# The second mixture of experts summed into a running total instead of being gathered at the end

## The chip, the core and the metric

The kernel runs on one core of one Trainium2 chip. The time is device microseconds of one execution; the time before is 2389.68 us, the median of three runs (2387.06 to 2390.26). The engines are named as in the profile: PE (TensorE, the matmuls), PEld (its weight loads), DVE (VectorE), ACT (ScalarE), POOL (GpSimd, which also issues indirect DMAs), SP (SyncE, which issues most other DMAs).

## What is computed

Four layers on x [2048, 512], each added to x: graph attention, a mixture of experts, a product with the symmetric normalised adjacency, and a second mixture. The change concerns the last. Each token goes to its two best of 8 experts, at most CAP = 512 tokens to one expert, the earlier tokens first:

```
logits = xf @ Wr + br
topv, topi = jax.lax.top_k(logits, K)
gates = jax.nn.softmax(topv, axis=-1)
...
keep = (sel > 0) & (rank < cap)
...
xg = xpad[buf]
h = jax.nn.gelu(jnp.einsum('ecd,edh->ech', xg, W1) + b1[:, None, :], approximate=False)
out = jnp.einsum('ech,ehd->ecd', h, W2) + b2[:, None, :]
weighted = out * w[..., None]
final = jnp.zeros((N + 1, C), xf.dtype).at[buf.reshape(-1)].add(weighted.reshape(-1, C))
...
x = x + final
```

## The kernel before

The stages run one after the other, each a block of instruction streams, one stream for each engine, with semaphores between them; a block ends when all engines are through. The order in a stream is the order of the code.

`attention` (from line 498) fills the tables that later stages scatter into with zeros, from SyncE's stream, ahead of the rows `attn_s_row` of heads 2 to 15. `route` (line 846) scores the tokens, ranks them in their experts, and lets GpSimd scatter the normalised rows into the table `sent1` at `put_at` (`dispatch`, line 1074), slot e * 512 + rank; with `spill` SyncE also writes the rows of x to DRAM (`x3`). VectorE leaves the slots in `get_from` and the weights, zero for a token that found no place, in `weight`.

`experts_mlp` (line 1498) goes through the eight experts. An expert's weights come in eight chunks of 1 MB, W1 in chunks 0 to 3 and W2 in chunks 4 to 7, into four buffers `raw`; SyncE issues a chunk when the buffer's last content has been split (`w_low`). ScalarE rounds a chunk to `w_hi`, VectorE makes the rest `w_lo` (`w_part`; wN stands for the split of chunk N). For the up part TensorE does three matmuls for each product (high by high, high by low, low by high) into `h_ps`, ScalarE applies the gelu and rounds to `h_hi`, VectorE makes `h_lo`. The down part adds into four banks `y_ps[s]`, one for each 128 rows; one matmul group of a chunk goes over the four m, and inside over the four s. At the end of an expert VectorE adds the bias row `b2_row`, which GpSimd fetches for each expert (`finish`, line 1697), and SyncE stores the 512 rows into `back1` (`store`, line 1542). In the loop over experts the store stands behind the next expert's chunks 0 to 3 and ahead of its chunk 4. TensorE, ScalarE and VectorE work on expert e + 1 while the tail of expert e is finished. While expert 0 starts, SyncE also loads x back from `x3` (`x_back`).

`combine_out` (line 1106) follows when `experts_mlp` is over: GpSimd gathers 32 times 128 rows from `back1` at `get_from`, VectorE multiplies each by its weight and adds it to x (`add_rows`, line 1094), and SyncE stores the sums in six pieces.

In the names of the rows `moe_` is `experts_mlp`, `get_y` a gathered tile of `combine_out`, `one_seq` the tile of x there, `sent` the table that is scattered into, `sym_y` the same gathers after the first mixture.

## Time and profile before

| | us |
|---|---|
| median of three runs | 2389.68 |
| the profiled execution, its own time | 2393.24 |
| its span, first to last instruction | 2391.6 |
| PE busy | 1977.8 (83%) |
| DVE busy | 1353.9 (57%) |
| ACT busy | 1053.9 (44%) |
| POOL busy | 528.0 (22%) |
| attention, about | 190 to 710 |
| second mixture: its experts | 1594 to 2331 |
| `combine_out` | 2337 to 2391.6 |

The profile is of one execution, so the parts below are read against its span of 2391.6 us. A share of busy time is a mean over all stages; for one change the stage that it touches is read by itself, in the table of stretches and in the timelines.

### The profile page before, as it was taken

How to read it: one execution, taken by the hardware profiler on the slowest of the kernel's cores; microseconds unless marked ns; L12 is line 12 of the kernel's file. 1: busy time of each engine (PE TensorE's matmuls, PEld its weight loads, DVE VectorE, ACT ScalarE, POOL GpSimd, SP SyncE). 2: the span in 40 equal slices, each digit the busy share in tenths (PEclk: the TensorE clock that was granted, in tenths of full speed). 3: DMA queues.
4: the chain of work that ended last, by engine and by line, in shares of the span. 5: the costliest groups of instructions: out<-in, count | busy, mean ns of one | idle time of the engine just before them, and what ended most of it. 6: DMA issues, size and time to landing. Idle time of an engine off the chain costs nothing. (4 is left out here: it accounts for less than half of the span.)

```text
span 2391.6 us, 40088 instructions
## 1 busy us (share of the span) xinstructions
PE 1977.8 (83%) x16165; PEld 1731.8 (72%) x16165; DVE 1353.9 (57%) x1687; ACT 1053.9 (44%) x1050; POOL 528.0 (22%) x365
## 2 busy tenths in 40 slices
PE   4584999999988519999935989729999999999990
PEld 4574999999986219999934878418888888888870
DVE  2667899999968617777669121533334324334323
ACT  4228888888803215555412033215435435435420
POOL 3263455544411050000055500140000000000005
PEclk7696999999999859999968999869999999999995
DMA  7608311110002076777565422245324324324307
GB/s 273 246 0 321 114 38 38 38 38 38 20 22 72 2 284 218 246 251 254 190 220 194 158 75 66 95 168 195 114 83 156 115 89 149 116 95 145 113 15 228
DMA packets 143803, 316.37 MB, mean 132 GB/s; under 512 B 10367, under 2 KB 34047, under 8 KB 139568
## 3 DMA queue, kind: packets, MB, share of 16 engines
q1 hardware_dynamic: 132800, 282.36, 33.5%
q0 software_dynamic: 10880, 32.20, 4.5%
q8 instruction: 98, 1.61, 0.3%
q14 instruction: 25, 0.20, 0.0%
HBM read 243.40 MB, written 74.58 MB: 133 GB/s over the span
## 5 line engine op out<-in xcount | busy, mean ns | idle before, releaser
L687 PE MATMUL attn_acc<-attn_parts,attn_mask 128*128 128x198 bf16 (+1 forms) x4096 | 470.3, 231 | 56.2 <-DVE attn_mask L626 37.6
L687 PEld LDWEIGHTS attn_acc<-attn_parts,attn_mask 128*128 128x128 fp8e4 x4096 | 392.8, 100 | 60.1 <-issue 58.0
L584 ACT ACTIVATE attn_mask<-attn_s_row,gat_big_s 128x2048 fp8e4<-128x2048 f32 x208 | 395.1, 1987 | 72.1 <-PE attn_acc L689 58.4
L689 PE MATMUL attn_acc<-attn_parts,gat_adj 128*128 128x99 bf16 x2048 | 286.8, 213 | 0.0
L1685 DVE TENSOR_TENSOR moe_w_lo<-moe_raw,moe_w_hi 128x2048 fp32r<-128x2048 f32 x64 | 146.7, 2293 | 232.8 <-ACT moe_w_hi L1642 232.8
L1642 ACT CAST moe_w_hi<-moe_raw 128x2048 fp32r<-128x2048 f32 x64 | 122.1, 1908 | 221.1 <-PE moe_y_ps L1613 192.0
L689 PEld LDWEIGHTS attn_acc<-attn_parts,gat_adj 128*128 128x128 fp8e4 x2048 | 205.2, 100 | 0.0
L319 PE MATMUL moe_h_ps<-moe_x_hi,moe_w_hi 128*128 128x512 f32 x512 | 199.3, 389 | 1.6 <-DVE moe_x_lo L1690 1.6
L1613 PE MATMUL moe_y_ps<-moe_w_hi,moe_h_hi 128*128 128x512 f32 x512 | 200.0, 391 | 0.0
L1613 PE MATMUL moe_y_ps<-moe_w_hi,moe_h_lo 128*128 128x512 f32 x512 | 199.3, 389 | 0.0
L1613 PE MATMUL moe_y_ps<-moe_w_lo,moe_h_hi 128*128 128x512 f32 x512 | 199.2, 389 | 0.0
L321 PE MATMUL moe_h_ps<-moe_x_hi,moe_w_lo 128*128 128x512 f32 x512 | 199.2, 389 | 0.0
L320 PE MATMUL moe_h_ps<-moe_x_lo,moe_w_hi 128*128 128x512 f32 x512 | 199.2, 389 | 0.0
L689 PE MATMUL attn_acc<-attn_parts,attn_below 128*128 128x99 bf16 x2048 | 194.7, 209 | 0.0
L689 PEld LDWEIGHTS attn_acc<-attn_parts,attn_below 128*128 128x128 fp8e4 x2048 | 187.2, 96 | 0.0
L626 DVE TENSOR_TENSOR attn_mask<-attn_mask,gat_adj 128x2048 int32<-128x2048 int32 x64 | 170.1, 2658 | 17.6 <-ACT attn_mask L584 15.6
L1695 DVE TENSOR_TENSOR moe_h_lo<-moe_hf,moe_h_hi 128x512 fp32r<-128x512 f32 x128 | 87.7, 689 | 149.9 <-ACT moe_h_hi L1657 149.9
L1488 PE MATMUL sym_acc<-diffuse_z_hi,sym_s 128*128 128x512 f32 x256 | 105.0, 410 | 62.1 <-DVE diffuse_z_lo L1428 61.2
L1729 POOL DMA_DIRECT2D moe_b_row<-in_L_ffn_b_dram x8 | 4.4, 550 | 656.6 <-DVE moe_y L1702 650.3
L1654 ACT ACTIVATE moe_hf<-moe_h_ps,moe_b_col 128x512 f32<-128x512 f32 x128 | 88.0, 688 | 116.6 <-PE moe_h_ps L321 116.3
L1078 POOL DMA_INDIRECT sent<-one_seq,all_put_at x64 | 64.6, 1009 | 255.7 <-DVE all_put_at L1041 171.2
L319 PEld LDWEIGHTS moe_h_ps<-moe_x_hi,moe_w_hi 128*128 128x128 f32 x512 | 96.1, 188 | 21.7 <-issue 1.8
(284 smaller groups left out, 4546.7 us busy)
## 6 DMA issues: line engine op xcount, KB each, us to landing
moe_raw<-in_L_ffn_W_dram SPq DMA_DIRECT2D x64, 1024.0 KB, 5.2
moe_wg<-in_L_ffn_w_gate_dram SPq DMA_DIRECT2D x23, 768.0 KB, 6.3
moe_wu<-in_L_ffn_w_up_dram SPq DMA_DIRECT2D x23, 768.0 KB, 7.9
moe_wd<-in_L_ffn_w_down_dram SPq DMA_DIRECT2D x23, 768.0 KB, 9.4
adj_a<-in_adj_dram SPq DMA_DIRECT2D x16, 1024.0 KB, 4.8
attn_s_row<-s_rows SPq DMA_DIRECT2D x16, 1024.0 KB, 4.7
sym_a<-in_adj_dram SPq DMA_DIRECT2D x32, 512.0 KB, 4.3
sent<-all_zeros SPq DMA_DIRECT2D x1, 11776.0 KB, 38.2
```

What stands on the lines that cost most here:

```text
L319: pe.matmul(out, ah, bh, start=(j == 0), stop=False)
L320: pe.matmul(out, ah, bl, start=False, stop=False)
L321: mm = pe.matmul(out, al, bh, start=False, stop=(j == n - 1))
L584: act.activation(mask[u][:, j, :], s1_row[:, u, :], ACT.Sigmoid, bias=big_s2[:, j, h:h + 1], scale=BIG, saturate=False).then_inc(stepped, 1)
L626: dve.tensor_tensor(four, four, at, ALU.bitwise_and).then_inc(masked, 1)
L687: pe.matmul(o[:, 0:first], mask[u][:, j, cols], both[:, 0:first], start=(j == 0 and b % 2 == 0), stop=(j == NT - 1), skip_group_check=True)
L689: mm = pe.matmul(o[:, 3 * C1:6 * C1], second, both[:, 3 * C1:6 * C1], start=False, stop=(j == NT - 1), skip_group_check=True)
L1488: pe.matmul(acc[b][:], lhs, z_hi[:, j, :], start=(j == 0), stop=False)
L1613: mm = pe.matmul(y_ps[s][:], a[n * MC + m][:, s * P:(s + 1) * P], b[(NC + n) % 2][:, m, :], start=(n == 0 and m == 0 and q == 0), stop=(n ...
L1642: act.copy(w_hi[n % 2][:], raw[:, n % R]).then_inc(w_high, 1)
L1654: act.activation(hf[:, m % 2, :], h_ps[m % 2][:], ACT.Gelu, bias=b1_col[:, bass.ds(e, 1), n * MC + m]).then_inc(act_done, 1)
L1685: dve.tensor_tensor(w_lo[n % 2][:], raw[:, n % R], w_hi[n % 2][:], ALU.subtract).then_inc(w_low, 1)
```

## The change

The weight and the token of each slot are made known to the expert stage: `route` writes pairs (token, weight) into `tag`, and GpSimd scatters them into a table `tags1` at the head of `experts_mlp`; empty slots hold a pad token (N to N + 127), filled in during `attention`. The rows of x are spilled to `total`, which has 128 pad rows. Expert by expert GpSimd then loads 512 pairs, VectorE makes integer tokens of them (`take_tokens`) and multiplies the biased rows by the weight, and GpSimd adds them into `total` at the tokens with four indirect DMAs that accumulate in DRAM, each waiting for the one before. For the last expert the 512 rows of `total` are gathered into `base`, `total` is copied to `out` by four DMAs on SyncE between the last weight chunks, and the sums are scattered over the copy. `last_chunk` turns the loops of the last chunk, so that the four banks end one after the other. `combine_out`, `back1`, `x_back` and `store` go. VectorE's and GpSimd's loops over experts are written out.

```diff
@@ attention, SyncE, behind the loop over heads
+                sp.dma_start(tags.rearrange("(b p) c -> p b c", p=P),
+                             k.no_token[:].rearrange("p (a c) -> p a c", a=1).to_broadcast([P, tags.shape[0] // P, 2])
+                             ).then_inc(cleared, 16)
+                sp.dma_start(total[N:N + P, :], k.zeros[:]).then_inc(cleared, 16)
@@ route
+                    for q in range(TOPK):
+                        pool.iota(tag_of[:, q, :, 0], pattern=[[P, NT]], base=0, channel_multiplier=1,
+                                  allow_small_or_imprecise_dtypes=True).then_inc(token_set, 1)
...
-                    ch.link(dve.tensor_tensor(weight[:], weight[:], kept[:], ALU.mult))
+                    dve.tensor_tensor(tag_of[:, :, :, 1], weight[:], kept[:], ALU.mult).then_inc(tagged, 1)
@@ experts_mlp, SyncE
-                for q in range(4):
-                    sp.dma_start(x_sb[:, 4 * q:4 * q + 4, :],
-                                 x_from[512 * q:512 * q + 512, :].rearrange("(t p) d -> p t d", p=P)).then_inc(x_back, 16)
...
-                    store(e)
                 for n in range(R, 2 * NC):
                     sp.wait_ge(w_low, 2 * NC * (E - 1) + n - R + 1)
                     chunk(E - 1, n)
-                store(E - 1)
-                sp.wait_ge(stored, 16 * (E + 1))
-                sp.wait_ge(x_back, 64)
+                    if n == R:
+                        sp.wait_ge(added, 16 * CT * (E - 1))
+                    q = n - R
+                    sp.dma_start(out[512 * q:512 * q + 512, :].rearrange("(p t) d -> p (t d)", p=P),
+                                 total[512 * q:512 * q + 512, :].rearrange("(p t) d -> p (t d)", p=P)).then_inc(copied, 16)
+                sp.wait_ge(copied, 64)
+                sp.wait_ge(final, 16 * CT)
@@ TensorE
+                def last_chunk():
+                    e, n = E - 1, NC - 1
+                    pe.wait_ge(w_low, 2 * NC * e + NC + n + 1)
+                    for s in range(CT):
+                        for m in range(MC):
...
+                        mm.then_inc(down, 1)
@@ VectorE
+                def take_tokens(e):
+                    dve.wait_ge(tag_in, 16 * (e + 1))
+                    dve.tensor_copy(token[:, e % 2, :], tag[:, e % 2, :, 0]).then_inc(token_ready, 1)
...
-                    dve.wait_ge(stored, 16 * e + 16)
+                    dve.wait_ge(added, 16 * CT * e)
                     for s in range(CT):
-                        dve.tensor_tensor(y[:, s, :], y_ps[s][:], b2_row[:], ALU.add).then_inc(y_done, 1)
+                        dve.tensor_tensor(y[:, s, :], y_ps[s][:], b2_row[:], ALU.add).then_inc(biased, 1)
+                    for s in range(CT):
+                        dve.wait_ge(biased, CT * e + s + 1)
+                        dve.tensor_scalar(y[:, s, :], y[:, s, :], tag[:, e % 2, s, 1:2], None, ALU.mult).then_inc(y_done, 1)
...
+                    for s in range(CT):
+                        dve.wait_ge(based, s + 1)
+                        dve.wait_ge(down, NC * (e + 1) + s)
+                        dve.scalar_tensor_tensor(out=y[:, s, :], in0=y_ps[s][:], scalar=tag[:, e % 2, s, 1:2], in1=base[:, s, :],
+                                                 op0=ALU.mult, op1=ALU.add).then_inc(y_done, 1)
@@ GpSimd
+                for n in range(NT):
+                    for q in range(TOPK):
+                        pool.indirect_dma_start(out=tags, out_offset=bass.IndirectOffsetOnAxis(ap=put_at[:, q, n:n + 1], axis=0),
...
+                pool.wait_ge(told, SENT)
+                for e in range(E):
+                    if e:
+                        pool.wait_ge(y_done, START + CT * e)
+                        pool.wait_ge(added, 16 * CT * (e - 1))
+                    pool.dma_start(b2_row[:], b2[e:e + 1, :].to_broadcast([P, D])).then_inc(b2_in, 16)
+                    pool.dma_start(tag[:, e % 2, :, :], tags[e * CAP:(e + 1) * CAP, :].rearrange("(s p) c -> p s c", p=P)).then_inc(tag_in, 16)
+                    if e == E - 1:
+                        continue
+                    pool.wait_ge(token_ready, e + 1)
+                    for s in range(CT):
+                        pool.wait_ge(y_done, START + CT * e + s + 1)
+                        if CT * e + s:
+                            pool.wait_ge(added, 16 * (CT * e + s))
+                        pool.indirect_dma_start(out=total, out_offset=bass.IndirectOffsetOnAxis(ap=token[:, e % 2, s:s + 1], axis=0),
+                                                in_=y[:, s, :], in_offset=None, compute_op=ALU.add).then_inc(added, 16)
...
+                pool.wait_ge(copied, 64)
+                for s in range(CT):
+                    pool.wait_ge(y_done, START + CT * (E - 1) + s + 1)
+                    pool.indirect_dma_start(out=out, out_offset=bass.IndirectOffsetOnAxis(ap=token[:, (E - 1) % 2, s:s + 1], axis=0),
+                                            in_=y[:, s, :], in_offset=None, bounds_check=N - 1, oob_is_err=False).then_inc(final, 16)
```

GpSimd's stream from the second `route` to the end, before (a row is line, operation, what is written from what, shape; xN for N in a row):

```order
L1078 DMA sent<-one_seq,all_put_at 4096x512 x32
...
L1729 ISA
L1729 DMA moe_b_row<-in_L_ffn_b_dram 128x512
L1726 REGISTER_ALU
L1726 COMPARE_AND_BRANCH
...
L1089 DMA get_y<-back,all_get_from 128x512 x32
```

and after, where the three rows of an expert stand seven times:

```order
L1092 DMA sent<-one_seq,all_put_at 4096x512 x32
...
L1751 DMA tags<-all_tag,all_put_at 4096x2 x32
L1759 DMA moe_b_row<-in_L_ffn_b_dram 128x512
L1760 DMA moe_tag<-tags 128x4x2
L1768 DMA total<-moe_y,moe_token 2176x512 x4
...
L1759 DMA moe_b_row<-in_L_ffn_b_dram 128x512
L1760 DMA moe_tag<-tags 128x4x2
L1773 DMA moe_base<-total,moe_token 128x512 x4
L1779 DMA out_dram<-moe_y,moe_token 2048x512 x4
```

The 32 gathers are gone; 32 scatters of tags stand ahead of the first bias row, the next expert's bias row and tags behind the four adds of the expert before, and four gathers and four scatters at the end.

SyncE's stream from the last chunks of the loop over experts to the end, before:

```order
L1540 DMA moe_raw<-in_L_ffn_W_dram 128x4x512
L1543 REGISTER_ALU
L1545 ISA
L1545 DMA back<-moe_y 128x4x512
L1557 REGISTER_ALU
L1557 COMPARE_AND_BRANCH
L1540 DMA moe_raw<-in_L_ffn_W_dram 128x4x512 x4
L1545 DMA back<-moe_y 128x4x512
```

and after:

```order
L1529 DMA moe_raw<-in_L_ffn_W_dram 128x4x512
L1538 REGISTER_ALU
L1538 COMPARE_AND_BRANCH
L1529 DMA moe_raw<-in_L_ffn_W_dram 128x4x512
L1557 DMA out_dram<-total 16x16384
L1529 DMA moe_raw<-in_L_ffn_W_dram 128x4x512
L1557 DMA out_dram<-total 16x16384
```

The store between the chunks is gone in every expert, and in the last one a copy of 1 MB stands behind each of its chunks 4 to 7, the first of them with the wait for all adds so far.

VectorE's stream at the end of an expert, before:

```order
L1685 TENSOR_TENSOR moe_w_lo<-moe_raw,moe_w_hi 128x2048
L1699 REGISTER_ALU
L1702 TENSOR_TENSOR moe_y<-moe_y_ps,moe_b_row 128x512 x4
L1720 REGISTER_ALU
L1720 COMPARE_AND_BRANCH
```

and after, from the split of chunk 6 to the next expert's first low parts:

```order
L1683 TENSOR_TENSOR moe_w_lo<-moe_raw,moe_w_hi 128x2048 x2
L1697 CAST moe_token<-moe_tag 128x4
L1688 TENSOR_TENSOR moe_x_lo<-moe_xT_ps,moe_x_hi 128x512 x4
L1683 TENSOR_TENSOR moe_w_lo<-moe_raw,moe_w_hi 128x2048 x3
L1704 TENSOR_TENSOR moe_y<-moe_y_ps,moe_b_row 128x512 x4
L1707 TENSOR_SCALAR moe_y<-moe_y,moe_tag 128x512 x4
L1693 TENSOR_TENSOR moe_h_lo<-moe_hf,moe_h_hi 128x512 x4
```

Four multiplies stand between the adds and the next expert's low parts, and the cast of the tokens, with its wait for the tags, between the split of chunk 6 and the next expert's x.

## Rows read from the trace of the kernel before

**Rows 1.** Stretches: us, busy us (count) by engine, PEclk, DMA share, GB/s

```profile
1594.00:1610.00 16.00, 4.19 (x17) 3.15 (x17) 5.05 (x6) 4.71 (x6) 0.60 (x1) 0.54 0.90 305
...
2243.00:2329.23 86.23, 86.23 (x381) 71.09 (x379) 29.06 (x27) 32.85 (x39) 0.54 (x1) 1.00 0.19 64
2329.23:2391.60 62.37, 0.00 (x0) 0.00 (x0) 26.23 (x36) 0.00 (x0) 32.90 (x32) 0.52 0.75 219
```

**Rows 2.** Timeline, the tail: start us, us, engine, line, operation [idle before <-releaser]

```profile
2328.84 0.39 PE L1613 MATMUL moe_y_ps<-moe_w_hi,moe_h_lo 128*128 128x512 f32 x1
2329.27 2.48 DVE L1702 TENSOR_TENSOR moe_y<-moe_y_ps,moe_b_row 128x512 f32<-128x512 f32 x4 [17.47 <-PE moe_y_ps L1613]
...
2337.23 1.01 POOL L1089 DMA_INDIRECT get_y<-back,all_get_from  x1 [87.10 <-PEq L1114]
...
2363.89 1.19 POOL L1089 DMA_INDIRECT get_y<-back,all_get_from  x1 [0.30 <-DVE one_seq L1102]
...
2387.96 0.75 DVE L1102 SCALAR_TENSOR_TENSOR one_seq<-get_y,all_weight,one_seq 128x512 f32<-128x512 f32 x1 [0.27 <-DMA get_y<-back,all_get_from]
```

**Rows 3.** Line 1078, the 64 row scatters: issue to landing

```profile
DMA to landing us min/median/max: 2.2/2.7/7.6
```

**Rows 4.** Timeline of VectorE, expert 6 to expert 7

```profile
2246.38 2.48 DVE L1702 TENSOR_TENSOR moe_y<-moe_y_ps,moe_b_row 128x512 f32<-128x512 f32 x4
2248.78 1.28 DVE L1695 TENSOR_TENSOR moe_h_lo<-moe_hf,moe_h_hi 128x512 fp32r<-128x512 f32 x2
...
2298.62 2.29 DVE L1685 TENSOR_TENSOR moe_w_lo<-moe_raw,moe_w_hi 128x2048 fp32r<-128x2048 f32 x1 [7.39 <-ACT moe_w_hi L1642]
```

**Rows 5.** Timeline of VectorE, the normalisation ahead of the second router

```profile
1526.46 7.39 DVE L969 TENSOR_SCALAR one_seq<-two_x,all_mean,all_rstd 128x512 f32<-128x512 f32 x16 [0.55 <-PEq L172]
```

**Rows 6.** Timelines of ScalarE and TensorE in expert 7

```profile
2250.39 0.69 ACT L1654 ACTIVATE moe_hf<-moe_h_ps,moe_b_col 128x512 f32<-128x512 f32 x1 [1.37 <-PE moe_h_ps L321]
...
2252.91 0.39 PE L319 MATMUL moe_h_ps<-moe_x_hi,moe_w_hi 128*128 128x512 f32 x1
...
2287.00 1.91 ACT L1642 CAST moe_w_hi<-moe_raw 128x2048 fp32r<-128x2048 f32 x1
```

**Rows 7.** Timeline in the second router, GpSimd and VectorE side by side

```profile
1553.93 0.98 POOL L1078 DMA_INDIRECT sent<-one_seq,all_put_at  x1 [0.30 <-issue]
...
1555.21 0.97 POOL L1078 DMA_INDIRECT sent<-one_seq,all_put_at  x1 [0.30 <-issue]
1555.39 0.18 DVE L1029 TENSOR_SCALAR route_keep<-route_pos 128x32 f32<-128x32 f32 x1
```

**Rows 8.** Line 1089, the 64 row gathers: issue to landing

```profile
DMA to landing us min/median/max: 3.4/4.5/9.7
```

**Rows 9.** DMA issues: queue, count, KB each, median us from issue to landing

```profile
moe_b_row<-in_L_ffn_b_dram POOLq DMA_DIRECT2D x8, 256.0 KB, 7.5
...
sym_y<-back,all_get_from POOLq DMA_INDIRECT x32, 3.7
...
route_w<-in_L_ffn_Wr_dram SPq DMA_DIRECT2D x1, 16.0 KB, 2.2
```

**Rows 10.** Timeline of SyncE's queue, the weight chunks 4 to 7 of expert 7

```profile
2249.72 20.14 SPq L1540 DMA_DIRECT2D moe_raw<-in_L_ffn_W_dram  x4
```

**Rows 11.** Timeline, the first rows of expert 0: issue and use

```profile
1595.23 0.51 SPq L1548 DMA_DIRECT2D moe_x<-sent  x1
...
1604.65 1.94 PE L1593 MATMUL moe_xT_ps<-all_ident,moe_x 128*128 128x128 f32 x8 [7.91 <-DMA moe_x<-sent]
```

**Rows 12.** Timeline of VectorE in expert 0, behind w6

```profile
1677.16 1.29 DVE L1690 TENSOR_TENSOR moe_x_lo<-moe_xT_ps,moe_x_hi 128x512 fp32r<-128x512 f32 x2 [7.70 <-ACT moe_x_hi L1647]
```

**Rows 13.** Timeline of the opening block, an iota

```profile
2.94 0.17 POOL L148 IOTA all_block_id<- 128x23 f32 x1
```

**Rows 14.** Timeline of SyncE's queue, the end of the attention

```profile
310.27 308.71 SPq L572 DMA_DIRECT2D attn_s_row<-s_rows  x11
712.28 0.38 SPq L737 DMA_DIRECT2D outp_w<-in_L_gnn_W_out_dram  x1
```

More of the change, by code:

```diff
@@ L495, in _, with attention @@
                 sp.wait_ge(wrote, 16)
-def attention(nc, k, adj8, seq, ea, eb, g, ns2, big_s2, s1_rows, tables):
+def attention(nc, k, adj8, seq, ea, eb, g, ns2, big_s2, s1_rows, tables, tags, total):
     HB = NT // 2
@@ L843, in _, with route @@
                 rounds(pe, NT, 2, step)
-def route(nc, k, tag, x_sb, mean, rstd, W_r, b_r, xn, put_at, get_from, weight, block_expert, table=None, spill=None):
+def route(nc, k, tag, x_sb, mean, rstd, W_r, b_r, xn, put_at, get_from, weight, block_expert, table=None, spill=None, tag_of=None):
     capped = block_expert is None
@@ L1103, in add_rows @@
                                  in1=x_sb[:, tile, :], op0=ALU.mult, op1=ALU.add).then_inc(added, 1)
-def combine_out(nc, tag, table, get_from, weight, x_sb, out):
-    with ExitStack() as st:
-        c = Ctx(nc, st, tag)
-        R = 12
-        y = c.sb("y", [P, R, D])
-        got = [c.sem(f"got{r}") for r in range(R)]
-        added, stored = c.sem("added"), c.sem("stored")
-        with nc.Block() as block:
-            @block.gpsimd
-            def _(pool):
-                gather_rows(pool, table, get_from, y, got, added, range(NT))
-            @block.vector
-            def _(dve):
-                for tile in range(NT):
-                    add_rows(dve, tile, y, got, added, weight, x_sb)
-            @block.sync
-            def _(sp):
-                for first, last in ((0, 4), (4, 8), (8, 12), (12, 14), (14, 15), (15, 16)):
-                    sp.wait_ge(added, TOPK * last)
-                    sp.dma_start(out[first * P:last * P, :].rearrange("(t p) d -> p t d", p=P),
-                                 x_sb[:, first:last, :]).then_inc(stored, 16)
-                sp.wait_ge(stored, 96)
 def experts_gated(nc, k, block_expert, xn, put_at, table, w_gate, w_up, w_down, returned):
@@ L1495, in _, with experts_mlp @@
                     pe.sem_inc(used, 1)
-def experts_mlp(nc, k, x_sb, table, W1, b1, W2, b2, returned, x_from):
+def experts_mlp(nc, k, table, put_at, tag_of, tags, W1, b1, W2, b2, total, out):
     MC = D // P
@@ L1621, in expert @@
                     for n in range(NC):
-                        down_chunk(e, n)
+                        if last and n == NC - 1:
+                            last_chunk()
+                        else:
+                            down_chunk(e, n)
                         if n == 1 and not last:
@@ L1718, in expert_ @@
                             w_part(e + 1, n - NC + 2)
-                    finish(e)
-                with dve.Fori(0, E - 1) as e:
-                    expert_(e, False)
-                expert_(E - 1, True)
+                        if n == 0:
+                            take_tokens(e)
+                    if last:
+                        finish_last()
+                    else:
+                        finish(e)
+                for e in range(E):
+                    expert_(e, e == E - 1)
@@ L1750, in graph_moe_kernel @@
         put_at, get_from = c.sb("put_at", [P, TOPK, NT], U32), c.sb("get_from", [P, TOPK, NT], U32)
-        weight = c.sb("weight", [P, TOPK, NT])
+        weight, tag = c.sb("weight", [P, TOPK, NT]), c.sb("tag", [P, TOPK, NT, 2])
         constants(nc, k)
```

66 lines of the change are left out of this document (44 added, 22 removed).

## The prediction

> **What bounds the kernel now.** Read first the table of stretches [rows 1]. From 1610 to 2329.23 us the eight experts of the second mixture run, TensorE is busy in all 86.23 us that are shown of the last one, at a granted clock of 1.00. Then 62.37 us follow in which TensorE does nothing. Next the timeline of that tail [rows 2]: the last matmul starts at 2328.84 and ends at 2329.23; VectorE adds the bias (2.48 us), SyncE stores `back`, the blocks change over, and from 2337.23 GpSimd issues 32 row gathers whose rows VectorE adds one by one; the last add starts at 2387.96, its store lands, and the span ends at 2391.6. This tail is a chain of gather issues and landings with nothing beside it. So what the change takes from the tail counts in full, and what it adds to the expert stage counts only where it holds up TensorE.
>
> **The tail.** Removed: the 62.4 us behind the last matmul. In their place, for the last 128 rows of expert 7: VectorE wakes in 0.04 us (2329.23 to 2329.27 [rows 2]); one multiply-add of the same form as the present one, 0.75 us [rows 2]; GpSimd wakes on it in 0.3 us (the gather at 2363.89 [rows 2]); an indirect scatter of 128 rows of 2 KB, issue included, 2.7 us, the median of the 64 row scatters already there (2.2 to 7.6) [rows 3]; and the end. That last step: in the old tail 2.9 us lie between the last add's end (2388.71 [rows 2]) and 2391.6, with the landing of a last store of 128 rows in them; less 2.2 to 2.7 for that landing [rows 3] this leaves 0.2 to 0.7, taken as 0.4. Sum 0.04 + 0.75 + 0.3 + 2.7 + 0.4 = 4.2 us, with bounds 3.7 and 9.1 from the scatter's ends. The other three scatters of expert 7 go earlier, because the new order of the last chunk finishes one output bank every 12 matmuls, 2.7 us apart. The tail gives 62.4 - 4.2 = **58.2 us back**.
>
> **The finish of each expert.** VectorE does four adds (2.48 us, from 2246.38 [rows 4]) and now four multiplies by the weight. A 128x512 multiply out of SBUF is nearest to the 16 normalisations that took 7.39 us, 0.46 us each [rows 5], so 1.85 us. Behind it on VectorE stands the next expert's first low part, at 2248.78 [rows 4]; it would end at 2248.78 + 1.85 + 0.64 = 2251.3. The third gelu, which waits for it, now starts at 2250.39 [rows 6] and would start at 2251.4, ending at 2252.1; TensorE needs it for the fifth group of the chunk, at 2252.91 [rows 6]. The cover is 0.8 us, so the price is nothing. If a multiply took as long as the multiply-add, 0.75 us, TensorE would lose about 0.4 us in each of seven experts, 3 us. GpSimd writes descriptors while VectorE still multiplies. In the trace a scalar operation on VectorE started at 1555.39 and took 0.18 us in the middle of a GpSimd issue from 1555.21 to 1556.18, and neither was longer than its neighbours [rows 7]; I take no contention. The Trainium skill (SBUF — State Buffer, Who interferes with whom) says the opposite for some modes: such an operation on VectorE and GpSimd's descriptor writing can lock each other out for a whole instruction. By that rule up to 0.97 us would be added at each finish, and the sum would be some 2 us worse. The small row here may not be in that mode, so it does not settle the rule.
>
> **The accumulating scatters.** Seven experts end with four indirect scatters that add into `total`, each waiting for the one before. The trace has no adding DMA. Lower bound: a plain scatter, 2.7 us [rows 3]. Upper: a gather and a scatter in turn at their slowest, 9.7 + 7.6 = 17.3 us [rows 3, 8]. I take a gather and a scatter at their medians less one issue, 3.7 + 2.7 - 1.0 = 5.4 us [rows 3, 7, 9], since the nearest rows move the same 256 KB, and call it L. The multiplies of expert 6 let the first go at 2248.86 + 0.46 = 2249.3; four take 4 x (0.3 + L) = 22.8 us, so they are done at 2272.1. That is beside expert 7's matmuls, if nothing that TensorE needs waits for it. Two things do.
>
> First, SyncE. In expert 7 it stops after weight chunk 4 until the four adds are done, then issues 1 MB from `total` to `out`, then chunk 5, and so on. Chunk 5 is issued today at about 2250 (the four chunks from 2249.72 on [rows 10]), since the queue is held by the store of `back`; that hold goes. ScalarE takes chunk 5 up at 2287.00 [rows 6]; VectorE is through with it 7.39 us before 2298.62, at 2291.2 [rows 4], so the two splits take 4.2 us. TensorE starts on the chunk at 2296.6: chunks 5, 6 and 7 are 144 matmuls before the last one's end, at 86.23 / 381 = 0.226 us each [rows 1]. So chunk 5 must have landed by 2296.6 - 4.2 = 2292.4. As the second megabyte in a queue it needs about 10 us (the expert's first rows: issued 1595.23 behind a chunk, used at 1604.65 [rows 11]). It lands at 2282, **10 us in hand**, price nothing; the price starts where 2249.3 + 4(0.3 + L) + 10 passes 2292.4, at L = 8.0 us, and is 4L - 31.9 us from there.
>
> Second, the tags of the next expert. GpSimd loads them behind the fourth issue, and VectorE takes them up after the next expert's w6 part, at 2298.62 + 2.29 = 2300.9 [rows 4], with 7.7 us idle behind it as in every expert but the last [rows 12]. They would be there 3L + 10.8 us after 2249.3 (three full steps, a fourth issue, two DMA issues, and 7.5 us to land like the bias row [rows 9]), at 2276. The price would start at L = 16.2 and is 3L - 48.5 us per expert.
>
> **The start of the expert stage.** GpSimd now opens with 32 scatters of 128 pairs of 8 bytes, one each 1.28 us [rows 7], 41 us, done by about 1639, plus tag load by about 1649. VectorE asks at 1677.16 - 7.70 = 1669.5 [rows 12]: 20 us in hand. But these scatters share the DMA engines with the first weight chunk and the expert's rows, for which TensorE waits 7.91 us until 1604.65 [rows 11]. Small packets: 16 KB of router weights in 512 runs of 32 bytes took 2.2 us to land [rows 9], so at most 69 ns for each of 32 packets on an engine. Eight packets per engine each 1.28 us then cost at most 0.55 of 1.28 us, and the 9.8 us of the two loads grow by at most 7.4. The other end: the 256 KB bias row [rows 9], now issued in that stretch, moves behind the tags, 0.9 us at the 305 GB/s of the stretch [rows 1]. I take **+1 us**, near the lower end, because 2.2 us is mostly the latency of one DMA. The four reloads of x stand behind the loads that matter in SyncE's queue; their removal gives nothing.
>
> **The rest.** One more iota in the opening block, 0.17 us on GpSimd [rows 13] and partly beside its neighbours: +0.1 us on the path. Two iotas before the dispatch lie in GpSimd's wait for the router. The tag fill and the zeroed pad rows are issued behind the last `attn_s_row`, which SyncE has sent by 619, with 93 us until its next block at 712.28 [rows 14]; the tag weights replace a chained step. Nothing for these.
>
> **Sum.** 2391.6 - 58.2 + 1.0 + 0.1 = 2334.5 us of span. The profiled execution took 2393.24, 1.64 around its span, so 2336.1; the median of the runs is 3.56 us below that execution, which gives **2333 us**, 2.4% less.
>
> **The rivals.**
> A. *Chunk 5 is late.* L lies between 8 and 15 us. For it: four serial adds stand before a load on one queue, and single gathers took 9.7 us [rows 8]. Against: that row is from a crowded stretch, the scatters of expert 6 meet one chunk load. At 9.7 the price is 7 us, at 12 it is 16: 2340 to 2349. Chance 0.13.
> B. *Tag scatters crowd the start.* 4 to 7 us more than taken: 2337 to 2340. Chance 0.08. The Trainium skill (DMA: Bandwidth & Descriptors, Specifications) speaks for this one: transfers under 512 bytes are written by reading and modifying memory; no row here shows 8-byte writes.
> C. *The tail is not as short as said*: if the four banks of the last chunk were finished after the last matmul instead of one by one, or if its scatter landed like the slowest (7.6), 4 to 5 us more: 2337 to 2338, with both 2342. Chance 0.09.
> D. *Slower than before.* The chain of adds becomes the bound. At L = 17.2 us chunk 5 costs 37 us and the tags 3.1 us in each of seven experts, 59 together, which eats the gain; at 20 us it is 48 + 81 = 129, and 2333 + 129 = 2462. For it: an adding DMA is unmeasured, and 17.2 is the sum of the slowest rows. Against: it is 3.2 times the value from medians. Chance 0.04.
>
> **How the numbers follow.** The forecast's own range is 2328 to 2338, chance 0.66. The range reaches down to 2327 (scatter 2.2, start -0.9, and the lowest run of before, 2.6 us under the median) and up to 2347, which holds B and C and most of A and leaves out the rest of A and D. About 0.2%, 5 us, is what can be told from no change: faster 0.95, within 0.01, slower 0.04 (D).
>
> **What would show it.** In the profile of the changed kernel: last matmul near 2330 and end of span 4 to 5 us later; four adds into `total` landing in about 5 us each; no idle time of TensorE in expert 7 for `moe_raw` chunk 5; the first group of expert 0 at 1610 to 1612; gelus still released by TensorE, not by VectorE. The forecast is wrong if an add takes over 8 us, if the first matmul of expert 0 comes after 1615, or if the copies into `out` hold the last scatters.

## The result, and the profile after

The changed kernel takes **2346.97 us** (median of 4 runs, 2344.64 to 2350.51) against 2389.97 us for the kernel before (4 runs, 2387.06 to 2393.4). The ratio is 0.9821, with a 95% interval from 0.9802 to 0.9839. It is faster, as forecast, but by 43 us where 57 were expected: 14 us above the forecast of 2333, outside the forecast's own range of 2328 to 2338 and at the very end of the wide one (2347). The profiled execution took 2350.51 us with a span of 2348.8 us, 14.3 us above the span of 2334.5 us in the sum.

The stretches of the expert stage, to be laid beside [rows 1]: SyncE's first issue to TensorE's first up matmul, the next 12 us, the rest up to the end of the last matmul, and the tail. Columns are us, busy us (count) by engine, granted clock, DMA share, GB/s.

```profile
1602.46:1620.30 17.84, 4.40 (x18) 3.20 (x18) 5.35 (x6) 4.72 (x6) 13.45 (x13) 0.50 0.89 214
1620.30:1632.30 12.00, 12.00 (x46) 9.80 (x47) 4.18 (x4) 6.64 (x8) 9.56 (x9) 0.86 1.04 212
1632.30:2340.29 707.99, 701.23 (x3140) 579.47 (x3138) 276.79 (x287) 299.40 (x346) 96.68 (x63) 1.00 0.39 119
2340.29:2348.80 8.51, 0.00 (x1) 0.00 (x0) 0.75 (x1) 0.00 (x0) 0.97 (x1) 0.71 0.01 0
```

The same stretches of the kernel before, without its tail:

```profile
1594.36:1610.50 16.14, 4.20 (x18) 3.17 (x18) 5.31 (x6) 5.21 (x6) 0.60 (x1) 0.56 0.93 314
1610.50:1622.50 12.00, 12.00 (x53) 9.93 (x54) 4.37 (x4) 6.74 (x9) 0.00 (x0) 1.00 1.05 386
1622.50:2329.23 706.73, 699.98 (x3133) 578.39 (x3131) 259.98 (x243) 298.67 (x345) 3.80 (x7) 1.00 0.34 113
```

Four things can be read from these lines. The stage now begins 8.1 us later (1602.46 against 1594.36), so something was lost long before the experts. The start is 17.84 us long where it was 16.14. In the next 12 us TensorE is busy throughout, but at a mean clock of 0.86 it gets through 46 matmuls where there were 53; from there on the two kernels run alike, and from the first up matmul to the last one's end it is 720.0 against 718.7 us. The tail is 8.5 us, where 62.4 stood and 4.2 were forecast. The shortfall adds up (17.14 is the 16.14 of before and the +1 of the prediction): 8.1 + (17.84 - 17.14, since +1 was forecast) + 1.3 + (8.5 - 4.2) - 0.1 for the iota, which is part of the 8.1, gives 14.3 us.

The tail, which answers to [rows 2], from the timeline: VectorE's last multiply-add and GpSimd's last scatter. No instruction follows it in the records, and the span ends at 2348.8. The line behind these two is from the view of the scatters' source line: by the semaphores the four landed 2.1 to 2.3 us after their issues, so the last had landed by 2344.3.

```profile
2340.40 0.75 DVE L1720 SCALAR_TENSOR_TENSOR moe_y<-moe_y_ps,moe_tag,moe_base 128x512 f32<-128x512 f32 x1 [1.97 <-PE moe_y_ps L1596]
2341.94 0.97 POOL L1779 DMA_INDIRECT out_dram<-moe_y,moe_token  x1 [1.74 <-DVE moe_y L1720]
```

```profile
DMA to landing us min/median/max: 2.1/2.1/2.3
```

Of the 8.1 us, 7.2 come from the attention and what stands ahead of it: its last matmul starts at 714.4 us; before, it started at 707.2. The other 0.9 us lie between the attention and the experts and were not traced to a cause. Windows of 4 us there, of the kernel before:

```profile
620.00:624.00 4.00, 4.00 (x80) 4.00 (x78) 3.97 (x2) 4.00 (x3) 4.00 (x3) 1.00 0.57 233
624.00:628.00 4.00, 4.00 (x70) 4.00 (x68) 3.97 (x3) 4.00 (x3) 3.65 (x3) 1.00 0.01 4
628.00:632.00 4.00, 4.00 (x85) 4.00 (x83) 3.90 (x4) 1.46 (x1) 3.65 (x3) 1.00 0.00 0
632.00:636.00 4.00, 4.00 (x67) 4.00 (x65) 3.97 (x3) 3.05 (x2) 1.20 (x2) 1.00 0.02 4
636.00:640.00 4.00, 4.00 (x84) 4.00 (x81) 3.93 (x3) 4.00 (x3) 0.00 (x0) 1.00 0.00 0
```

and of the changed kernel:

```profile
620.00:624.00 4.00, 4.00 (x85) 4.00 (x83) 3.97 (x3) 4.00 (x4) 3.83 (x4) 1.00 1.67 160
624.00:628.00 4.00, 2.88 (x45) 2.78 (x43) 3.93 (x3) 3.68 (x2) 3.65 (x3) 1.00 1.74 5
628.00:632.00 4.00, 0.00 (x0) 0.00 (x0) 3.90 (x4) 0.00 (x0) 3.65 (x3) 0.79 0.89 38
632.00:636.00 4.00, 3.83 (x45) 3.74 (x45) 3.96 (x3) 0.00 (x0) 0.21 (x1) 0.50 0.21 29
636.00:640.00 4.00, 4.00 (x63) 4.00 (x62) 3.97 (x2) 1.12 (x1) 0.00 (x0) 0.86 0.00 0
```

The DMA engines are at their busiest from 620 to 628 us (the profile's share passes 1 there, so the times of its packets overlap) while they move 160 and then 5 GB/s: these are the 4096 packets of 8 bytes of the tag fill. Some 9 us behind their issue TensorE stops for 5.3 us, and afterwards it runs at the lower clock for a while (0.50 of full speed: 1.2 instead of 2.4 GHz). In the waits, the pause has no releaser: nothing in the records was waited for (first line; the second, from the timeline, is the fill's issue):

```profile
PE attn_acc L693 <- issue: 5.3, 1, 5.3
```

```profile
617.88 0.42 SPq L575 DMA_DIRECT2D tags<-all_no_token  x1
```

VectorE, which makes the masks, is busy throughout and does not hold TensorE up; ScalarE stops because TensorE no longer frees masks. The loss is counted below as the time in which TensorE is not busy plus busy time times (1 - clock), from the 4 us windows between 616 and 644 us: 5.3 + 2.5 us here, nothing in the kernel before.

### The profile page after: what moved, and what is told of

It reads as the page before. It is cut to its first block and busy times, and to the rows that moved or that the text cites. A ratio compares the mean times of both kernels' runs of the same rounds, so it can differ in the third digit from the quotient of the medians.

```text
span 2348.8 us, 39881 instructions
## 1 busy us (share of the span) xinstructions
PE 1984.6 (84%) x16165; PEld 1736.6 (74%) x16165; DVE 1338.9 (57%) x1695; ACT 1054.0 (45%) x1050; POOL 617.9 (26%) x412
## 5 line engine op out<-in xcount | busy, mean ns | idle before, releaser
L1768 POOL DMA_INDIRECT total<-moe_y,moe_token x28 | 63.7, 2276 | 554.2 <-DVE moe_y L1707 455.7
L1608 PE MATMUL moe_y_ps<-moe_w_hi,moe_h_hi 128*128 128x512 f32 x496 | 193.6, 390 | 0.0
L1608 PE MATMUL moe_y_ps<-moe_w_hi,moe_h_lo 128*128 128x512 f32 x496 | 193.0, 389 | 0.0
L1608 PE MATMUL moe_y_ps<-moe_w_lo,moe_h_hi 128*128 128x512 f32 x496 | 193.0, 389 | 0.0
L1103 POOL DMA_INDIRECT sym_y<-back,all_get_from x32 | 31.8, 994 | 353.2 <-POOLq L104 330.2
```

What stands on the lines that cost most here:

```text
L1608: mm = pe.matmul(y_ps[s][:], a[n * MC + m][:, s * P:(s + 1) * P], b[(NC + n) % 2][:, m, :], start=(n == 0 and m == 0 and q == 0), stop=(n ...
```

## The experiments

The times of one kernel spread by 10 us and more from execution to execution, so each reading below rests first on the stretch concerned in the profiled execution, and only then on medians.

**The tag fill alone, on the kernel before.**

```
+ sp.dma_start(tags.rearrange("(b p) c -> p b c", p=P),
+              k.no_token[:].rearrange("p (a c) -> p a c", a=1).to_broadcast([P, tags.shape[0] // P, 2])
+              ).then_inc(cleared, 16)
...
```

> The kernel before with the tag fill alone: after the last row load of the attention, SyncE writes 4096 pairs of 8 bytes into a table that nobody reads. Theory: the many small packets hold back what feeds TensorE's instruction stream, so TensorE pauses some 5 us near 627 us, the last matmul of the attention comes at about 714 us instead of 707, and the time rises by 7 us over the kernel before, to about 2397. Rival 1 (the zeroed pad rows or chance moved the attention in the changed kernel): the last matmul stays at 707 and the time stays within 2 us of the kernel before.

Measured: 2397.7 us (10 runs, 2390.04 to 2402.64) against 2391.48, ratio 1.0027 (1.0015 to 1.004). The median rose by 6.2 us. The profiled execution is the fastest of the ten, and there the pause is small: 1.5 us lost between 616 and 644, and the last attention matmul starts at 707.6, not at 714 as I expected. So the fill costs time without the rest of the change, but how much depends on the execution.

**The same 32 KB in 256 packets of 128 bytes, in the changed kernel.**

```
- pool.iota(k.no_token[:], pattern=[[0, 2]], base=N, channel_multiplier=1,
+ pool.iota(k.no_token[:].rearrange("p (b c) -> p b c", c=2), pattern=[[8, 16], [0, 2]], base=N, channel_multiplier=1,
...
- sp.dma_start(tags.rearrange("(b p) c -> p b c", p=P),
-              k.no_token[:].rearrange("p (a c) -> p a c", a=1).to_broadcast([P, tags.shape[0] // P, 2])
-              ).then_inc(cleared, 16)
- sp.dma_start(total[N:N + P, :], k.zeros[:]).then_inc(cleared, 16)
+ sp.dma_start(tags.rearrange("(b p f) c -> p b (f c)", p=P, f=16),
+              k.no_token[:].rearrange("p (a c) -> p a c", a=1).to_broadcast([P, 2, 32])).then_inc(cleared, 16)
+ sp.dma_start(total[N:N + 2 * P, :].rearrange("(b p) d -> p b d", p=P),
+              k.zeros[:].rearrange("p (a d) -> p a d", a=1).to_broadcast([P, 2, D])).then_inc(cleared, 16)
...
```

> The changed kernel with the same 32 KB of tags written as 256 descriptors of 128 bytes in place of 4096 of 8 bytes (the pad rows grow from 128 to 256 and all are zeroed). Theory (number of small packets): no pause of TensorE at 627 us, last attention matmul at about 707, time 7 us under the changed kernel, about 2340. Rival 1 (the zeroed pad rows do it): these are twice as many here, so the pause stays or grows, time 2347 to 2352. Rival 2 (chance): no definite change.

Measured: 2341.08 us (2340.08 to 2346.48), ratio 0.9785 (0.9768 to 0.9801). Nothing is lost between 616 and 644, although twice as many pad rows are zeroed, which rules those out. The last attention matmul did not come at 707 us as expected but at 711.5. This profiled execution, the slowest of the four, was already 6.2 us late before the attention, as GpSimd's reduction over the partitions for the softmax factors shows in the timeline, in the kernel before and here:

```profile
182.52 0.39 POOL L473 PARTITION_ALL_REDUCE factor_m<-factor_top  x1 [25.50 <-issue]
```

```profile
188.76 0.39 POOL L475 PARTITION_ALL_REDUCE factor_m<-factor_top  x1 [30.84 <-issue]
```

From there to the last attention matmul it is 522.7 us, against 524.7 in the kernel before and 531.5 in the changed one. So this stretch, and not the moment at which it ends, is compared below. What makes the stages ahead of it end 5 to 6 us later in some executions stays open; in the two traces of the changed kernel itself the reduction starts at 182.9 and 181.9, so the change does not bring it with it.

**The fill in 14 pieces, and a long transfer of large packets in its place, both on the kernel before.**

```
  sp.dma_start(s1_row[:, h % 2, :], s1_rows[h:h + 1, :].to_broadcast([P, N])).then_inc(rows_in[h % 2], 16)
+ a, b = (tags.shape[0] // P * (h - 2)) // (H - 2), (tags.shape[0] // P * (h - 1)) // (H - 2)
+ sp.dma_start(tags[a * P:b * P, :].rearrange("(b p) c -> p b c", p=P),
+              k.no_token[:].rearrange("p (a c) -> p a c", a=1).to_broadcast([P, b - a, 2])
+              ).then_inc(cleared, 16)
...
```

> The kernel before with the 4096 packets of 8 bytes split into 14 pieces of 256 or 384, one behind each row load of the attention. With the fill in one piece TensorE paused 1.5 us in the profiled execution, and the median was 6.2 us above the kernel before. Theory (TensorE's instructions, fetched in packets every 6 us or so, wait behind the queue of small packets until it is drained): each piece is drained in about 1 us, so no pause appears in the attention beside the seven that the kernel before has, and the time is that of the kernel before, within 1.5 us. Rival (a small packet costs the same wherever it is sent): 5 to 8 us over the kernel before, spread over the heads.

```
+ sp.dma_start(tags.rearrange("(b p) c -> p b c", p=P),
+              k.zeros[:].rearrange("p (a c) -> p a c", a=1).to_broadcast([P, tags.shape[0] // P, D])
+              ).then_inc(cleared, 16)
...
+ tags1 = scratch("tags1", [1024, D])
```

> The kernel before with 2 MB of zeros in 1024 packets of 2 KB, into a table that nobody reads, where the fill with 4096 packets of 8 bytes stood; it should keep the DMA engines busy for a similar 8 to 10 us. Theory as narrowed (small packets are the trouble): no pause of TensorE, time within 2 us of the kernel before. Rival (any transfer that fills the DMA engines for 8 us starves TensorE's instructions): a pause some 8 us behind the issue, 3 to 8 us more time.

Measured: pieces 2389.44 us, ratio 0.9996 (0.9985 to 1.0007); large packets 2393.04 us, ratio 1.0002 (0.9991 to 1.0013); 11 runs each beside 21 of the kernel before. Neither loses anything between 616 and 644. The 2 MB took 11.7 us to land, so DMA engines that were merely full did not stop TensorE here, nor did small packets in short bursts. Lines of the transfers from 612 to 640 us (packets, MB, share of 16 engines). The kernel before:

```profile
q8 instruction: 4, 0.07, 0.9%
```

The changed kernel:

```profile
q1 hardware_dynamic: 4400, 1.34, 67.3%
q8 instruction: 3, 0.05, 2.2%
tags<-all_no_token SPq DMA_DIRECT2D x1, 32.0 KB, 16.4
```

With the large packets:

```profile
q8 instruction: 4, 0.07, 1.1%
tags<-all_zeros SPq DMA_DIRECT2D x1, 2048.0 KB, 11.7
```

The queue named for instructions moves a packet of 16 KB now and then. One takes 0.9% x 16 x 28 / 4 = 1.0 us in the kernel before, 1.2 us beside the large packets, and 2.2% x 16 x 28 / 3 = 3.3 us beside the tag fill. This mean hides one slow packet. In the 2 us from 622 to 624 one such packet starts in each of the following traces: the changed kernel, the kernel before, and the changed kernel with one plain store, which comes below:

```profile
q8 instruction: 1, 0.02, 21.2%
```

```profile
q8 instruction: 1, 0.02, 2.8%
```

```profile
q8 instruction: 1, 0.02, 2.7%
```

The first took 21.2% x 16 x 2 = 6.8 us, the others 0.9 us. It was under way when TensorE stopped at 626.9. The other four traces in which TensorE stopped for 5 us or more have a packet of 6.0 to 8.1 us there as well. That fits the reading that TensorE ran out of instructions, and the absence of any releaser fits too. The Trainium skill (Runtime: NRT & Kernel Launch, Instruction fetch mechanics) says that an engine's instructions are refilled in blocks of 16 KB over a DMA queue of its own, mostly hidden, and that a taken branch can leave the engine waiting for its target. The size of the packets agrees, and the pauses of 3.2 to 3.9 us at each turn of TensorE's loop would fit the branch; if the reading is right, the refill is not hidden here beside small packets. What is shown is that the burst of small packets causes the pause; that it does so through the instruction packets is the likeliest reading, not a separate proof. The records do not name the engine that a packet is for, and one trace speaks against slow packets as the whole cause: with one plain store TensorE stopped for 2.9 us, though the packet ahead of the pause took only 0.9 us.

**The tag scatters held until the first rows are split.**

```
+ pool.wait_ge(x_low, KD)
  for n in range(NT):
      for q in range(TOPK):
          pool.indirect_dma_start(out=tags, out_offset=bass.IndirectOffsetOnAxis(ap=put_at[:, q, n:n + 1], axis=0),
```

> The changed kernel with the 32 tag scatters held until VectorE has made the last low part of the first expert's rows. Theory (the scatters crowd the first loads): the time from SyncE's first issue of the expert stage to the first matmul of the first group falls from 17.8 to about 16.1 us and the time by 1.5 to 3 us, 2344 to 2345.5; the tags are still in place before VectorE asks for them, or late by a few us at most without TensorE noticing. Rival (the slower start is spread of the loads, not the scatters): start stays at 17 to 18 us.

Measured: 2348.17 us (2337.28 to 2349.01), ratio 0.9801 (0.9773 to 0.9829). The start of the expert stage fell to 14.77 us (1603.63 to 1618.40), below the 16.1 expected. TensorE's wait for the first rows, from the waits of the kernel before, the changed one, and this one:

```profile
PE moe_xT_ps L1593 <- DMA moe_x<-sent: 7.9, 1, 7.9
```

```profile
PE moe_xT_ps L1577 <- DMA moe_x<-sent: 9.4, 1, 9.4
```

```profile
PE moe_xT_ps L1577 <- DMA moe_x<-sent: 6.3, 1, 6.3
```

The scatters cost 3.1 us there. Without them the start is 1.4 us shorter than before the change and the wait 1.6 us; the bias row and the reloads of x no longer stand there, and which of them gave this back is not shown. The median did not follow, against the expectation of 2344 to 2345.5. The profiled execution is 2.1 us shorter than that of the changed kernel (spans 2346.7 and 2348.8), but such a gain is lost in the spread of the four runs, 2337 to 2349. Laid over the kernel with 128-byte packets, the same edit does not show in the ratio to the kernel before either: 0.9783 with it (below), 0.9785 without. So the gain is read from the stretch alone. The slow clock of the first 12 us stays as well:

```profile
1618.40:1630.40 12.00, 12.00 (x47) 9.87 (x48) 4.37 (x4) 6.03 (x8) 9.01 (x9) 0.88 0.63 206
```

It comes without the change too. In the kernel before with the fill in pieces, whose expert stage is that of the kernel before, the 12 us from the first up matmul are:

```profile
1608.18:1620.18 12.00, 12.00 (x47) 9.81 (x48) 4.34 (x4) 6.06 (x8) 0.00 (x0) 0.88 1.05 407
```

The kernel before and its two other variants have 53 matmuls at 1.00 there, the changed kernel and its variants, nine traces, 40 to 47 at 0.74 to 0.88.

**The last four stores by SyncE, and the last one alone.** The first puts plain stores of SyncE, into fixed rows of the output, in place of all four final scatters, the second only in place of the last one; neither puts these rows where the tokens belong, and only the end of the span is read from them. The edit of the first:

```
- pool.wait_ge(copied, 64)
- for s in range(CT):
-     pool.wait_ge(y_done, START + CT * (E - 1) + s + 1)
-     pool.indirect_dma_start(out=out, out_offset=bass.IndirectOffsetOnAxis(ap=token[:, (E - 1) % 2, s:s + 1], axis=0),
-                             in_=y[:, s, :], in_offset=None, bounds_check=N - 1, oob_is_err=False).then_inc(final, 16)
+ for s in range(CT):
+     sp.wait_ge(y_done, START + CT * (E - 1) + s + 1)
+     sp.dma_start(out[s * P:(s + 1) * P, :], y[:, s, :]).then_inc(final, 16)
```

> The changed kernel with its last four stores issued by SyncE as plain stores into the first 512 rows of the output, in place of GpSimd's scatters to the tokens' rows, so the output is not the reference's. Theory (the 4.4 us between the landing of the last scatter and the end of the span are the price of a block whose last DMA comes from GpSimd): last matmul to end of span falls from 8.5 to about 4.5 us, the time to about 2343. Rival (the end of a block costs this after any late DMA, or the scatter lands later than its record says): 8 to 9 us stay.

> The changed kernel with only the last of its four final scatters replaced by a plain store that SyncE issues, to the fourth 128 rows of the output, so the output is not the reference's. Theory (GpSimd's own end of the block after its last DMA is what the span waits for): GpSimd's last issue is then 2.7 us earlier, and the tail falls from 8.9 to about 6.2 us. Rival (what counts is only the landing of the last data, and a scatter lands later than recorded): tail as with four plain stores, 3.7 us.

Measured from the start of the last matmul to the end of the span: 8.9 us in the changed kernel, 3.7 with four plain stores, 6.1 with one (medians 2343.84 and 2345.02 us). The last issues in the timeline, four plain stores (span 2343.4):

```profile
2341.01 0.33 SPq L1562 DMA_DIRECT2D out_dram<-moe_y  x1
```

one plain store (span 2337.6):

```profile
2330.83 0.97 POOL L1783 DMA_INDIRECT out_dram<-moe_y,moe_token  x1 [1.69 <-DVE moe_y L1724]
2332.83 0.36 SPq L1562 DMA_DIRECT2D out_dram<-moe_y  x1
```

From the end of GpSimd's last issue to the end of the span it is 5.9 us in the changed kernel and 5.8 us in the last trace, where SyncE's store is issued 2 us after it. From SyncE's last issue with four plain stores it is 2.1 us. So the end follows GpSimd's last issue, not whichever store is issued last; as the changed kernel's last scatter had landed by 2344.3, at least 4.5 us lie behind its landing, unless the records give landings too early. What GpSimd does in this time is not in the records. A row of the kernel before could have told it: its last dispatch scatter of the second router ends its issue at 1589.10, and SyncE's first issue of the next block, the one ahead of [rows 11], stands at 1594.36, 5.3 us later.

```profile
1588.13 0.97 POOL L1078 DMA_INDIRECT sent<-one_seq,all_put_at  x1 [0.31 <-issue]
1594.36 0.34 SPq L1535 DMA_DIRECT2D moe_b_rows<-in_L_ffn_b_dram  x1
```

**All four banks done with the last matmul.**

```
- if last and n == NC - 1:
-     last_chunk()
- else:
-     down_chunk(e, n)
+ down_chunk(e, n)
...
- dve.wait_ge(down, NC * (e + 1) + s)
+ dve.wait_ge(down, NC * (e + 1))
```

> The changed kernel with the last weight chunk in the old order, so that all four output banks of expert 7 are done only with the last matmul. Theory (only the last quarter's multiply-add, scatter and end lie behind the last matmul): three more scatter issues of about 1.28 us each come behind it, the tail grows from 8.9 to about 12.7 us, the time by 4 us to about 2351. Rival (the end waits for something that the order of the banks does not touch, such as the copies into the output): tail stays at 9 us.

Measured: tail, from the start of the last matmul, 12.9 us against 8.9; time 2351.82 us (2347.26 to 2363.04), ratio 0.9855 (0.9832 to 0.9878). As expected: the order of the last chunk is worth the 4 us that rival C gave it. From the end of GpSimd's last issue to the end of the span it is 5.8 us here too.

**Each accumulating scatter twice.** The second one adds rows of zeros, so it costs time and changes no value.

```
...
- if CT * e + s:
-     pool.wait_ge(added, 16 * (CT * e + s))
+ for i, rows in enumerate((y[:, s, :], k.zeros[:])):
+     if CT * e + s + i:
+         pool.wait_ge(added, 16 * (2 * (CT * e + s) + i))
...
-                         in_=y[:, s, :], in_offset=None, compute_op=ALU.add).then_inc(added, 16)
+                             in_=rows, in_offset=None, compute_op=ALU.add).then_inc(added, 16)
```

> The changed kernel with each accumulating scatter followed, in the same chain of waits, by a second one that adds 128 rows of zeros to the same rows; the result is unchanged. In the changed kernel SyncE got past the four adds at 2285.65 us, some 25 us after the first of them; chunk 5 is needed about 18 us after that and takes about 10 to land, so 8 us were in hand. Theory of the prediction (adds are hidden up to that margin and delay chunk 5 beyond it): the four take 25 us more, TensorE waits 15 to 19 us for chunk 5 in expert 7, time 2362 to 2367, and the tags cost little or nothing. Rival 1 (something else hides the copies and chunk 5): time stays at 2347. Rival 2 (adds cost TensorE in every expert): over 2375, with waits in all experts.

Measured: 2362.01 us (2359.59 to 2371.35), ratio 0.9879 (0.9864 to 0.9894), 15 us over the changed kernel. The four scatters of expert 6 in the changed kernel, with the copies that wait for them:

```profile
2261.07 3.16 POOL L1768 DMA_INDIRECT total<-moe_y,moe_token  x1 [65.11 <-DVE moe_y L1707]
2268.83 2.25 POOL L1768 DMA_INDIRECT total<-moe_y,moe_token  x1 [4.60 <-issue]
2275.02 1.54 POOL L1768 DMA_INDIRECT total<-moe_y,moe_token  x1 [3.94 <-DMA total<-moe_y,moe_token]
2280.86 1.68 POOL L1768 DMA_INDIRECT total<-moe_y,moe_token  x1 [4.30 <-DMA total<-moe_y,moe_token]
2285.65 0.63 SPq L1557 DMA_DIRECT2D out_dram<-total  x1
```

From the first issue to the copies it is 24.6 us; with eight scatters it is 45.1 (2268.45 to 2313.51). TensorE then waits for chunk 5, in expert 7 alone, for less than the 15 to 19 us expected:

```profile
PE moe_y_ps L1608 <- DVE moe_w_lo L1683: 11.9, 1, 11.9
```

So 20.5 us more in the chain cost 11.9 us of waiting: by this estimate 8.6 us had been in hand. The rest of the 15 us is the lower clock behind the pause, in the window that follows it 5.09 us of work at half speed:

```profile
2324.00:2332.00 8.00, 5.09 (x12) 4.02 (x13) 4.67 (x3) 2.43 (x2) 0.00 (x0) 0.50 1.20 489
```

No other expert waits, so the tags were in time even behind eight scatters.

All 28 accumulating scatters of the changed kernel, from issue to landing:

```profile
DMA to landing us min/median/max: 4.6/6.5/8.6
```

**The changed kernel again, and both remedies together.**

> The changed kernel itself, once more, beside the two others. Theory (the fill costs more or less according to how it falls on TensorE's instruction loads): a pause of 1 to 6 us about 9 us behind the fill again, start of the expert stage 17.8 to 19.1 us, tail 8.9 us, time 2344 to 2351. Rival (the first profile was an outlier): start under 17 us or no pause.

Measured: 2348.03 us (2337.03 to 2354.82), ratio 0.9811 (0.9786 to 0.9835). In the profiled execution the pause was 6.5 us (1 to 6 expected) with 2.2 of low clock, the start 17.84 us, the tail 8.9 us.

> The changed kernel with both edits: the tag fill as 256 descriptors of 128 bytes, and the tag scatters held until the first expert's rows are split. Theory: both gains add, some 6 us from the attention and 3 us from the start of the expert stage, 2337 to 2339. Rival (the differences seen are spread of single executions): 2345 to 2348.

Measured: **2338.55 us** (5 runs; 2337.69 to 2338.6 but for the profiled one, 2347.34), ratio 0.9783 (0.977 to 0.9797). Nothing is lost from 616 to 644, and the start takes 14.9 us. The median is 8.4 us under that of the changed kernel, against the 9 expected from the two parts; but the ratio is that of the 128-byte packets alone (0.9785), so a gain from holding the scatters is not shown in the time. In the profiled execution at least it is largely given back: in the 12 us behind it TensorE gets through only 40 matmuls, at a clock of 0.74. Its profiled execution, like the one with 128-byte packets, was some 5 us late before the attention began.

The fill over all traces: time lost between 616 and 644 us (pause + low clock), and from the reduction ahead of the attention to the last attention matmul, in us.

| kernel | lost | reduction to last matmul |
|---|---|---|
| before | 0 + 0 | 182.5 to 707.2: 524.7 |
| before + fill in one burst | 1.5 + 0 | 185.9 to 707.6: 521.7 |
| before + fill in pieces | 0 + 0 | 183.6 to 706.6: 523.0 |
| before + 2 KB packets | 0 + 0 | 183.0 to 706.0: 523.0 |
| changed | 5.3 + 2.5 | 182.9 to 714.4: 531.5 |
| changed, again | 6.5 + 2.2 | 181.9 to 715.5: 533.6 |
| changed, tags held | 6.2 + 2.2 | 182.3 to 715.8: 533.5 |
| changed, four plain stores | 5.0 + 2.5 | 182.9 to 714.2: 531.3 |
| changed, banks at the end | 0.8 + 0 | 182.7 to 707.3: 524.6 |
| changed, adds doubled | 5.7 + 2.2 | 188.2 to 719.8: 531.6 |
| changed, one plain store | 2.9 + 1.3 | 183.0 to 708.1: 525.1 |
| changed, 128-byte packets | 0 + 0 | 188.8 to 711.5: 522.7 |
| changed, both remedies | 0 + 0 | 187.7 to 712.5: 524.8 |

All eight traces with the burst lose there, in five of them so much that the stretch takes 531 to 534 us; all five without it lose nothing and take 522 to 525. The other three with the burst lose 0.8 to 4.2 us, and their stretch, 522 to 525, is no longer than without it. Every trace also pauses 3.2 to 3.9 us at each of the seven turns of TensorE's loop over pairs of heads, with 0 to 3.0 us of low clock behind it; the pause beside the burst is one more.

## Why the prediction was right or wrong

- **What bounds the kernel, and the size of the gain: right.** The tail of 62.4 us went. The forecast failed in three terms of its sum, all against the change: the tag fill at nothing, the end of the tail at 0.4 us, and the start of the expert stage at +1 us.
- **The tag fill, "Nothing for these": wrong, and the largest miss, 6.8 us (531.5 against 524.7).** The step counted the cover of SyncE's queue (93 us until its next block) and asked nothing about who else needs the DMA engines meanwhile. TensorE does, most likely for its instructions: 8-byte packets in one burst stopped it for 0.8 to 6.5 us, with up to 2.5 us of lower clock behind that. With 128-byte packets the cost is gone, and the median is 5.9 us lower.
- **The start of the expert stage, "+1 us": wrong by 2 us.** The start grew by 1.7 us; the tag scatters alone cost 3.1 us, within the stated bounds of -0.9 to +7.4, offset by 1.4 to 1.6 us that most likely came from the removed loads, where the prediction had given the removed reloads nothing. The missing term was the clock: in the next 12 us it stood at 0.86 instead of 1.00, worth 1.3 us. As the stretch stays at 0.88 with the scatters held, and stood at 0.88 once on the kernel before, the scatters are not its cause; what is stays open. By the prediction's own sign (first matmul of expert 0 after 1615) the forecast was wrong: it came at 1620.3, and 8.1 us of that had been lost ahead of the stage. On rival B the Trainium skill's rule for transfers under 512 bytes (DMA: Bandwidth & Descriptors, Specifications) pointed the right way, but the scatters cost 3.1 us here, not the 5 to 8 that rival B comes to with the +1; no run tells whether that rule is the reason.
- **The end, "0.2 to 0.7, taken as 0.4": wrong by 4.3 us.** The multiply-add (0.75 us) came as said. The 0.4 was read from an end that SyncE's stores made; after GpSimd's own last DMA the block took 5.9 us from the end of the issue, where the scatter's 2.7 and the 0.4 left 2.1. That is 3.8 of the 4.3 us. Another 0.5 us is GpSimd's wake-up: VectorE ended at 2341.15, and GpSimd started at 2341.94, 0.8 us later instead of 0.3. The 0.30 of the row at 2363.89 was misread: it counts from the end of GpSimd's gather before, and the same 0.30 stands ahead of gathers that wait for nothing:

```profile
2362.64 0.95 POOL L1089 DMA_INDIRECT get_y<-back,all_get_from  x1 [0.30 <-issue]
```

  Rival C's price of 4 to 5 us came true by luck, by neither of the mechanisms it named. The early finish of three banks, on which this term also rests, is right: without it the tail is 4 us longer.
- **The finish of experts 0 to 6, "nothing": right.** The four multiplies took 1.66 us (1.85 forecast), and beyond the first 12 us the stage is not longer than its 53 - 46 matmuls of clock loss explain. No contention of VectorE with GpSimd shows: all 28 multiplies took 0.48 us, also those beside a scatter's issue. One sign that the prediction gave did not hold: the third gelu of expert 7 is released by VectorE. The prediction's own working had it late by 1 us (2251.4 instead of 2250.39), and TensorE does not wait for it.

```profile
2262.20 0.69 ACT L1652 ACTIVATE moe_hf<-moe_h_ps,moe_b_col 128x512 f32<-128x512 f32 x1 [2.12 <-DVE moe_h_lo L1693]
```

- **The accumulating scatters: right, with a margin about as said.** Four took 24.6 us (22.8 forecast), with 8.6 us left for chunk 5 (10 forecast). An issue took 1.5 to 3.2 us, longer than the 0.97 of a plain scatter, and an add landed after 6.5 us in the median (5.4 taken) and 8.6 at most. So one of the prediction's signs of being wrong, an add over 8 us, appeared without harm: its threshold of 8.0 us is for four such adds in a row. Rivals A and D did not happen, and the doubled scatters show A's mechanism at work beyond the margin.
- **The tags in time, "20 us in hand": right in that they cost nothing**; TensorE waited for them in no expert.

## What to carry to other kernels

A transfer that no engine waits for still needs a price if it is made of thousands of small packets while an engine runs a long loop: write it in wide packets or in pieces of a few hundred; both took the cost away here. When a tail is moved to another engine, read the end of a block from a block that ends on that engine, since the end came some 4 us later behind GpSimd's own DMAs here than behind SyncE's. And price removed transfers at the head of a stage too: what leaves the queue there may give time back, here probably 1.4 to 1.6 us.

## What the runs showed of the hardware that was not expected

- 4096 packets of 8 bytes in one burst stopped TensorE for 0.8 to 6.5 us, beginning some 8 to 11 us after their issue, while 2 MB in packets of 2 KB over 11.7 us did not; in the five traces with a pause of 5 us or more one 16 KB instruction packet took 6.0 to 8.1 us instead of about 1.
- TensorE's loop over pairs of heads pauses 3.2 to 3.9 us at each turn in every trace, and the granted clock falls to 0.50 behind some pauses.
- The block ends 5.8 to 5.9 us after GpSimd's last scatter issue and 2.1 us after SyncE's last store issue.
- An accumulating scatter of 128 rows of 2 KB occupies GpSimd for 1.5 to 3.2 us and lands after 4.6 to 8.6, a plain one occupies it for 0.97 and lands after 2.1 to 2.3 at the end of the kernel.
